# An image transformer that loads all its weights ahead, and a causal stage with a smaller mask and another order on TensorE

### What does this kernel compute?

```python
# images: 64 of 3 x 128 x 128; 16 patches of 32 x 32 each, 64 channels, 4 layers
x = _ln(patches, ln_p1_g, ln_p1_b) @ W_patch + b_patch
x = _ln(x, ln_p2_g, ln_p2_b)
x = jnp.concatenate([cls, x], axis=1) + pos            # 17 tokens an image
for i in range(DEPTH):                                 # DEPTH = 4, 4 heads of 64
    h = _ln(x, attn_ln_g[i], attn_ln_b[i])
    q, k, v = jnp.split(h @ Wqkv[i], 3, axis=-1)
    a = softmax(q k^T * scale)
    x = x + (a v) @ Wo[i] + bo[i]
    h = _ln(x, ff_ln_g[i], ff_ln_b[i])
    x = x + gelu(h @ W1[i] + b1[i]) @ W2[i] + b2[i]
x = _ln(x, ln_f_g, ln_f_b)
...
# causal attention over 64 sequences of 145 tokens, 4 heads of 16, 2 value heads, rotary positions
scores = jnp.where(causal, q k^T / 4, -1e30)
y = softmax(scores) v
x = x + y @ wo.T
```

### Which lines change?

The transformer's weights of all four layers get tiles of their own. They are loaded by 15 DMAs on the same queue directly behind the last images. In the patch stage, TensorE turns and combines them after the last image, and ScalarE copies the products around its second deviation. The transformer's loops are unrolled, without the increments of a gate semaphore in them. Its twelve tiles are cleared by GpSimd instead of VectorE.

In the causal stage the mask is built from one 29 x 29 triangle for each head, copied five times, and memsets; before, all five blocks of 145 columns were loaded. TensorE's order in a pass is changed: the turns of sequence n + 1 stand ahead of the scores of sequence n + 2.

```diff
+class VitWeights:
+    def load(self, eng, dram):
+        eng.dma_start(self.wqkv[:], dram["tok_Wqkv"].rearrange("l c n -> c l n")).then_inc(self.landed, 16)
...
+    def tensor(self, pe, ps, ident):
+        pe.wait_ge(self.landed, 16 * self.LOADS)
...
+        turn(0)
+        turn(1)
+        combine(0)
+        turn(2)
+        combine(1)
+        turn(3)
+        combine(2)
+        combine(3)
+    def scalar(self, act, ps, between):
...
+        copy_turned(0)
+        copy_turned(1)
+        between()
+        keep(0)
+        copy_turned(2)
+        keep(1)
+        copy_turned(3)
+        keep(2)
+        keep(3)
 # patch stage, sync
+        m.vit_weights.load(sp, m.dram)
         sp.wait_ge(dve_w.sem, dve_w.at("x_clear"))
 # patch stage, tensor, behind the loop over images
+        m.vit_weights.tensor(pe, ps, m.ident)
         phase_end(m, pe, ph)
 # patch stage, scalar
+        m.vit_weights.scalar(act, ps, second_deviation)
 # transformer stage, sync
-        with sp.Fori(0, DEPTH) as i:
-            sp.wait_ge(dve_s.sem, dve_s.before("x_b2_1", i))
-            sp.sem_inc(m.gate, 1)
-            at = bass.ds(i, 1)
-            sp.dma_start(wqkv[:], m.dram["tok_Wqkv"][at].rearrange("l c n -> c (l n)")).then_inc(wts.sem, 16)
...
 # transformer stage, tensor
-        with pe.Fori(0, DEPTH) as i:
-            pe.wait_ge(wts.sem, wts.at(i))
...
-            for k in range(3 * H):
-                mm = pe.transpose(ps[0:DH, k // 8, k % 8 * C:(k % 8 + 1) * C], wqkv[:, k * DH:(k + 1) * DH], m.ident[0:C, 0:C])
...
+        for i in range(DEPTH):
 # transformer stage, vector
-        for f in F2:
-            for z in (hT, tT, pr, pd, mixed, gl):
-                ins = dve.memset(z[f][:], 0.0)
...
 # transformer stage, gpsimd
+        for f in F2:
+            for z in (hT, tT):
+                ins = pool.memset(z[f][:], 0.0)
+        ins.then_inc(pool_c.mark("turned"), 1)
+        for z in (pr, pd, mixed, gl):
+            for f in F2:
+                ins = pool.memset(z[f][:], 0.0)
+        ins.then_inc(pool_c.mark("rest"), 1)
 # causal stage, sync
-            sp.dma_start(mask32[MB * h:MB * h + MB], by_query[:, h]).then_inc(wl, 16)
+            sp.dma_start(mask32[MB * h:MB * h + MB], by_query[0:MB, h, 0:MB]).then_inc(wl, 16)
 # causal stage, tensor, one_pass
                 attend(n, i)
+                if not (end and n + 1 >= NU):
+                    turn(n + 1, i)
                 if not (end and n + 2 >= NU):
                     scores(n + 2, i)
-                if not (end and n + 1 >= NU):
-                    turn(n + 1, i)
 # causal stage, vector
+        dve.memset(mask[:], 0.0)
...
+        for a, k, w, o in WIDE:
+            for j in range(a, a + k):
+                if w > MB * (j + 1):
+                    dve.memset(mask[:, START[j] + MB * (j + 1):START[j] + w], MASKED)
...
-            ins = dve.tensor_copy(group(mask, a, k, w, o), mask32[:, a:a + k, 0:w])
+            for j in range(a, a + k):
+                ins = dve.tensor_copy(mask[:, START[j] + MB * j:START[j] + MB * j + MB], mask32[:])
```

More of the change, by code:

```diff
@@ L84, in __init__, with turn, combine, copy_turned @@
         self.dram = dram
+class VitWeights:
+    DEPTH, H, DH, MLP = 4, 4, 64, 128
+    LOADS = 15
+    def __init__(self, nc, stack, whole):
+        sb = lambda n, s: stack.enter_context(nc.sbuf_tensor(n, s, F32))
+        D, H, DH, MLP = self.DEPTH, self.H, self.DH, self.MLP
+        self.wqkv, self.wo = sb("wqkv", [C, D, 3 * H * DH]), sb("wo_h", [DH, D, H, C])
+        self.w1, self.w2 = sb("w1_v", [C, D, MLP]), sb("w2_v", [MLP, D, C])
+        self.ag, self.ab = (sb(n, [2 * C, D]) for n in ("attn_g", "attn_b"))
+        self.fg, self.fb = (sb(n, [C, D]) for n in ("ff_g", "ff_b"))
+        self.b1 = sb("b1_col", [MLP, D])
+        self.bo, self.b2 = sb("bo_rows", [128, D, C]), sb("b2_rows", [128, D, C])
+        self.lfg, self.lfb = sb("ln_f_g_rows", [128, C]), sb("ln_f_b_rows", [128, C])
+        self.wT = [sb(f"wqkv_t{k}", [DH, 3 * H, C]) for k in range(2)]
+        self.wqk = sb("wq_wk", [C, D, H, C])
+        self.wvo = sb("wv_wo", [2 * C, D, H // 2, C])
+        self.landed = whole.enter_context(nc.semaphore("vit_weights_landed"))
+        self.pe = Steps(nc, whole, "vit_weights_pe", ["sums", "turned0", "turned1", "combined0", "turned2", "combined1", "turned3", "combined2", "combined3"])
+        self.act = Steps(nc, whole, "vit_weights_act", ["std", "copied0", "copied1", "std2", "kept0", "copied2", "kept1", "copied3", "kept2", "kept3"])
+    def load(self, eng, dram):
+        eng.dma_start(self.wqkv[:], dram["tok_Wqkv"].rearrange("l c n -> c l n")).then_inc(self.landed, 16)
+        eng.dma_start(self.wo[:].rearrange("d l h o -> d (l h) o"), dram["tok_Wo"].rearrange("l (h d) o -> d (l h) o", h=self.H)).then_inc(self.landed, 16)
+        eng.dma_start(self.w1[:], dram["tok_W1"].rearrange("l c n -> c l n")).then_inc(self.landed, 16)
+        eng.dma_start(self.w2[:], dram["tok_W2"].rearrange("l c n -> c l n")).then_inc(self.landed, 16)
+        for dst, name in ((self.ag[0:C], "attn_ln_g"), (self.ag[C:2 * C], "attn_ln_g"), (self.ab[0:C], "attn_ln_b"), (self.ab[C:2 * C], "attn_ln_b"),
+                          (self.fg[:], "ff_ln_g"), (self.fb[:], "ff_ln_b"), (self.b1[:], "b1")):
+            eng.dma_start(dst, dram[f"tok_{name}"].rearrange("l c -> c l"), allow_slow_non_contiguous=True).then_inc(self.landed, 16)
+        for dst, name in ((self.lfg, "ln_f_g"), (self.lfb, "ln_f_b")):
+            eng.dma_start(dst[:], dram[f"tok_{name}"].partition_broadcast(128)).then_inc(self.landed, 16)
+        for dst, name in ((self.bo, "bo"), (self.b2, "b2")):
+            eng.dma_start(dst[:].rearrange("p l c -> p (l c)"), dram[f"tok_{name}"].rearrange("l c -> (l c)").partition_broadcast(128)).then_inc(self.landed, 16)
+    def tensor(self, pe, ps, ident):
+        H, DH = self.H, self.DH
+        pe.wait_ge(self.landed, 16 * self.LOADS)
+        def turn(i):
+            if i >= 2:
+                pe.wait_ge(self.act.sem, self.act.at(f"copied{i - 2}"))
+            for k in range(3 * H):
+                mm = pe.transpose(ps[0:DH, 2 * (i % 2) + k // 8, k % 8 * C:(k % 8 + 1) * C], self.wqkv[:, i, k * DH:(k + 1) * DH], ident[0:C, 0:C])
+            mm.then_inc(self.pe.mark(f"turned{i}"), 1)
+        def combine(i):
+            wT, b = self.wT[i % 2], 4 + 2 * (i % 2)
+            pe.wait_ge(self.act.sem, self.act.at(f"copied{i}"))
+            if i >= 2:
+                pe.wait_ge(self.act.sem, self.act.at(f"kept{i - 2}"))
+            for h in range(H):
+                pe.matmul(ps[0:C, b, h * C:(h + 1) * C], wT[:, h, :], wT[:, H + h, :], start=True, stop=True)
+                mm = pe.matmul(ps[:, b + 1, h * C:(h + 1) * C], wT[:, 2 * H + h // 2 * 2:2 * H + h // 2 * 2 + 2, :].rearrange("d h c -> d (h c)"), self.wo[:, i, h, :],
+                               start=True, stop=True)
+            mm.then_inc(self.pe.mark(f"combined{i}"), 1)
+        turn(0)
[7 more added lines that the diff above has]
+    def scalar(self, act, ps, between):
+        H, DH = self.H, self.DH
+        def copy_turned(i):
+            act.wait_ge(self.pe.sem, self.pe.at(f"turned{i}"))
+            if i >= 2:
+                act.wait_ge(self.pe.sem, self.pe.at(f"combined{i - 2}"))
+            b = 2 * (i % 2)
+            act.activation(self.wT[i % 2][:, 0:8, :], ps[0:DH, b, :].rearrange("c (k o) -> c k o", o=C), ACT.Copy)
+            act.activation(self.wT[i % 2][:, 8:12, :], ps[0:DH, b + 1, 0:256].rearrange("c (k o) -> c k o", o=C), ACT.Copy).then_inc(self.act.mark(f"copied{i}"), 1)
+        def keep(i):
+            b = 4 + 2 * (i % 2)
+            act.wait_ge(self.pe.sem, self.pe.at(f"combined{i}"))
+            act.activation(self.wqk[:, i].rearrange("c h o -> c (h o)"), ps[0:C, b, 0:H * C], ACT.Copy, scale=DH ** -0.5)
+            for k in range(2):
+                rows = slice(C * k, C * k + C)
+                kept = act.activation(self.wvo[rows, i], ps[rows, b + 1, 0:H * C].rearrange("c (p h o) -> c p h o", p=H // 2, h=2)[:, :, k], ACT.Copy)
+            kept.then_inc(self.act.mark(f"kept{i}"), 1)
+        copy_turned(0)
[7 more added lines that the diff above has]
+        keep(3)
@@ L151, in patch_phase @@
     dve_s = Steps(nc, m.whole, "patch_dve", [f"{k}{s}" for s in range(2) for k in ("sq_reduced", "raw_copied", "sumsq_copied")])
-    pe_w = Steps(nc, m.whole, "patch_pe_w", ["sums"])
+    pe_w, act_f = m.vit_weights.pe, m.vit_weights.act
     dve_w = Steps(nc, m.whole, "patch_dve_w", ["ones", "gained", "ones_col", "biased", "wsum", "wbsum", "colsum", "bias", "eps", "x_clear"])
@@ L156, in patch_phase @@
     dve_f = Steps(nc, m.whole, "patch_dve_f", fin)
-    act_f = Steps(nc, m.whole, "patch_act_f", ["std", "std2"])
     def sync(sp):
@@ L235, in scalar, with second_deviation @@
         act.activation(tmp[:], var[:], ACT.Sqrt, bias=eps[:]).then_inc(act_f.mark("std"), 1)
-        act.wait_ge(dve_f.sem, dve_f.at("ss2"))
```

(107 more changed lines are left out.)

### Where does the old version spend its time?

The page is one execution under the profiler, slowest core; times in us unless marked ns, Lnnn a source line. Parts: engine busy times, 40 slices in busy tenths (PEclk is TensorE's granted clock), DMA queues, the critical chain, the costliest instruction groups (busy, mean ns, idle before and its releaser), DMA issues.

```text
span 2442.4 us, 38593 instructions
## 1 busy us (share of the span) xinstructions
PE 1781.0 (73%) x10700; PEld 1269.4 (52%) x10700; DVE 1228.4 (50%) x2358; ACT 829.8 (34%) x1797; POOL 312.6 (13%) x216
## 2 busy tenths in 40 slices
PE   6936666660546366999999997834888854899998
PEld 6935555540213234888888886413777743233332
DVE  4354353451346523566666563062888833555555
ACT  2203233230231112555555553131444421333333
POOL 0000000000000000000000000001444300755452
PEclk9998566665767656999999999965999955999999
DMA  6500000003000321111111113612000012754541
GB/s 119 103 12 1 7 0 6 6 0 99 0 0 0 76 64 46 48 51 49 49 49 49 50 49 101 216 45 50 20 19 19 10 22 54 141 121 98 122 100 38
DMA packets 162099, 128.96 MB, mean 53 GB/s; under 512 B 91952, under 2 KB 140524, under 8 KB 160556
## 3 DMA queue, kind: packets, MB, share of 16 engines
q1 hardware_dynamic: 162060, 128.50, 21.9%
HBM read 94.62 MB, written 33.56 MB: 52 GB/s over the span
## 4 chain that ended last, share of the span: by engine, by line
PE 62%; DVE 16%; issue 6%; DMA 6%; ACT 6%; SPq 4%; DVEq 0%; ACTq 0%; POOL 0%; POOLq 0%
PE banks L2382 8%; PE banks L1351 7%; PE banks L208 5%; PE banks L2395 4%; PE banks L1363 3%; PE banks L1377 3%; PE banks L1339 3%; PE banks L1804 3%; PE banks L1375 2%; PE banks L1573 2%; ACT jo_pr L1429 2%; PE banks L455 1%; DMA po_cx<-ctx_d 1%; PE banks L2110 1%; PE banks L1817 1%
## 5 line engine op out<-in xcount | busy, mean ns | idle before, releaser
L1471 DVE TENSOR_REDUCE jo_max<-banks 116x4 f32<-116x580 f32 x160 | 121.9, 762 | 199.1 <-PE banks L1351 199.1
L2514 POOL TENSOR_TENSOR ex_gz<-ex_z,ex_gate_rows 64x928 f32<-64x928 f32 x80 | 178.2, 2257 | 181.0 <-DMA ex_gate_rows<-gates_d 180.4
L2450 ACT ACTIVATE ex_silu<-banks 128x464 f32<-128x464 f32 (+2 forms) x220 | 122.5, 557 | 222.8 <-PE banks L2383 222.8
L1351 PE MATMUL banks<-jo_x,jo_q 128*116 128x290 f32 x640 | 194.9, 427 | 1.4 <-ACT jo_q L1420 0.9
L2033 POOL TENSOR_TENSOR ca_k<-ca_t 128x290 f32<-128x290 f32 x32 | 25.6, 801 | 1328.1 <-DVE ca_t L1970 1328.1
L2382 PE MATMUL banks<-ex_z,ex_wup 64*128 64x464 f32 x320 | 168.6, 608 | 7.3 <-issue 7.3
L2383 PE MATMUL banks<-ex_gz,ex_wup 64*128 64x464 f32 x320 | 168.7, 609 | 0.0
L1351 PEld LDWEIGHTS banks<-jo_x,jo_q 128*116 128x116 f32 x640 | 157.2, 279 | 9.6 <-issue 6.1
L1377 PEld LDWEIGHTS banks<-jo_v,jo_pt 128*116 128x116 f32 x1280 | 155.2, 182 | 12.8
L2491 DVE TENSOR_TENSOR ex_hid<-banks,ex_silu 128x464 f32<-128x464 f32 x160 | 101.5, 640 | 107.6 <-ACT ex_silu L2450 106.0
L1377 PE MATMUL banks<-jo_v,jo_pt 128*116 128x65 f32 x1280 | 149.2, 259 | 0.0
(11 more groups left out here) (436 smaller groups left out, 3557.3 us busy)
## 6 DMA issues: line engine op xcount, KB each, us to landing
po_cx<-ctx_d SPq DMA_DIRECT2D x64, 290.0 KB, 3.7
ex_gate_rows<-gates_d SPq DMA_DIRECT2D x20, 928.0 KB, 7.0
ctx_d<-jo_ctx SPq DMA_DIRECT2D x64, 280.0 KB
img<-in_x SPq DMA_DIRECT2D x96, 128.0 KB, 3.6
ex_gate_tail<-gates_d SPq DMA_DIRECT2D x160, 76.1 KB
jo_x<-xt_d SPq DMA_DIRECT2D x128, 36.2 KB, 2.0
ca_z<-zt_d SPq DMA_DIRECT2D x64, 72.5 KB, 2.2
ex_z<-zt_d SPq DMA_DIRECT2D x40, 116.0 KB, 2.6
```

The lines of the kernel that those rows point to most:

```text
L1351: mm = pe.matmul(ps[0:TM, 2 * u + k, 0:2 * T], q[s][:].rearrange("c s h -> c (s h)")[:, j::NJ], xs[s][:].rearrange("p f s -> p (f s)"), st ...
L1471: dve.tensor_reduce(mx[u][:].rearrange("p (j r) -> p j r", r=2), scored, X, ALU.max).then_inc(dve_sc.mark(f"max{n}"), 1)
L2450: act.activation(silu[n % 3][0:k], ps[0:k, 2 * (n % 3), 0:N], ACT.Silu).then_inc(act_s.mark(f"s{n}"), 1)
L2514: pool.tensor_tensor(gz[s][low, 2 * k:2 * k + 2].rearrange("c e (j p) -> c e j p", j=JG), z[s][low].rearrange("c (j p) -> c j p", j=JG).un ...
```

### How fast was the old version?

| | |
|---|---|
| time, median of 3 runs | 2433.72 us (2427.68 to 2434.1) |
| the profiled execution: its time, its span | 2444.19 us, 2442.4 us |
| TensorE, VectorE, ScalarE, GpSimd busy in the span | 73%, 50%, 34%, 13% |
| causal stage from 1710 to 1940 us: TensorE, VectorE, ScalarE busy | 196.28, 193.47, 103.82 of 230 us |
| TensorE's granted clock there (share of full speed) | 1.00 |
| one sequence on TensorE, start to start: attend, scores, turns | 0.45, 1.31, 0.76 us |
| a projection of two sequences | 1.24 us |

### What happened to the run time?

The kernel now needs 0.54% more time.

The changed kernel takes 2447.28 us (median of 6 runs, 2442.88 to 2450.44) against 2431.68 us for the kernel before, measured beside it (6 runs, 2427.68 to 2436.95): a ratio of 1.0054, 95% interval 1.0040 to 1.0069. It is slower by half a per cent.

The account below looks back on a forecast made before the run. No engine is full where the change acts; chains of waits bound the transformer and the causal stage's start. 77 us off less 66 for TensorE's new order and 1 for the patch tail gave 2424 us, range 2404 to 2462.

Parts of the forecast that it names:

- the strongest way to the other side: Causal loop: TensorE's idle time lowers its clock from 1.00, a sequence takes 5.3 us, about 2461 us; slower had chance 0.30.
- The gains: Transformer, its clears and the causal mask: together about 77 us off.
- Three layer ends: Transformer: second half's turns fall from about 293.3 to 278.9, about 14.5 us at each of three layer ends, 43 us.
- The first layer: Transformer's start: clears hold the first norm for 21.4 us; moving them to GpSimd takes 17 us off.
- The 4 us for a slower pace: Transformer's first norm: 4 us left for its slower pace while GpSimd clears beside it.
- The smaller mask: Causal stage's start: the mask's last 12.31 us of transfer and its slow issue go, 14 us off.
- The wait: Causal loop: turns wait for the exponential, about 4.7 us a sequence against 3.67, 66 us more over 62 sequences.
- a release of 0.3 us: Causal loop: allowed between the exponential's end and the turns, part of the 4.7 us a sequence.
- over a quarter: Causal loop: the share of time TensorE would be idle, as the condition for its clock falling from 1.00.

Follow-up runs that it names:

- the fill: The whole change plus 14, 4 and 14 small matmuls behind the attends of a pass's second, third and fourth sequence, results unread: 2393.16 us, ratio 0.9816.

### Why was the prediction wrong?

The prediction was 2424 us, 10 us faster, with a range of 2404 to 2462 and, as the strongest way to the other side, 2461 us with a lower clock in the causal loop. The time was 2447.28 us, slower by 0.54%: the forecast of the direction fell, while the range held the time.

**The main cause.** TensorE's new order in the causal stage, the turns of sequence n + 1 ahead of the scores of n + 2, costs more than all the rest gives. With that order put back in the changed kernel the time was 2354.99 us, 84.0 us less than the kernel before; with that order alone in the kernel before it was 2524.90 us, 85.9 us more. Each engine takes its steps in the order of the program (with the new order the scores at 1805.54 stand behind the turns at 1804.00 that waited 1.90 us, in the timeline above), so the swap leaves only one attend, and in every second case a projection, between a sequence's scores and its turns. VectorE's maximum and difference and ScalarE's exponential must fit there, and mostly do not: the turns of the changed kernel wait for the exponential, 63.3 us in all. With these waits, of up to 1.9 us each, the granted clock of the loop falls from 1.00 to between 0.76 and 0.83. Of the 88.1 us by which the stage grew, 32.3 are the wait and 55.8 the lower clock.

**The gains were right.** 77 us were forecast for the transformer, its clears and the mask, and 84.0 us were measured with the old order put back. Three layer ends were to give 14.5 us each, as the weights no longer stand between a layer's tokens and their turns. They did: the turns start 0.04 us behind the tokens, and a layer's period falls from 91.8 us (291.51 to 383.35) to 76.5 (176.86 to 253.39), three times 15.3 us. The first layer, without VectorE's clears ahead of its norm, gave 21 us where 17 were allowed for: its second half's turns begin 11.1 us into the stage and not 34.6, less 2.3 us by which the stage starts later. GpSimd's clear of a 128 x 2048 tile takes 1.81 us, VectorE's took 1.76. The 4 us for a slower pace were an estimate of the author's, and no run shows them. The smaller mask gave 15.9 us for 14; the issue of its four transfers, slow before with 10.60 us on SyncE, took 1.33 us.

**The wait was mis-sized.** The step was that a sequence, with its turns waiting for the exponential, takes "about 4.7 us" against 3.67, for 62 sequences 66 us more (by these figures 64 to 65). At a granted clock of 1.00, with small matmuls in the wait, a sequence took 4.40 us, and in the kernel before it took 3.89, both over 15 passes: 0.51 us for 62 sequences is 32 us, as the stage shows (298.3 against 266.0). Both ends of the difference were off. The 3.67 us was the distance of two sequences inside a pass and left out the last product of a pass of four, which the average holds. The 4.7 us allowed a release of 0.3 us (in the trace of before ScalarE's copy ends at 1806.02 and the attend that waits for it begins at 1806.35) and 0.76 us from turns to scores; the trace with the fill has 0.14 (exponential ends at 1806.96, turns at 1807.10) and 0.59 (scores' first matmul at 1807.69).

**The clock was taken for the lesser case.** This is the step that failed and turned the direction. "With TensorE idle for over a quarter of the causal loop, its granted clock falls from 1.00 there ... a sequence takes 5.3 us" was named as the way to the other side, and in kind it is what happened: 5.26 us a sequence, clock 0.76 to 0.83. The sum went by a clock of 1.00 and put this term at nothing. The lower clock costs 55.8 us, more than the wait that goes with it: with 32 small matmuls a pass in that wait, and all waits kept, the clock was 1.00, the stage took 298.3 us instead of 354.1 and the kernel 2393.16 us. The two levels of the clock stand in the timeline after: ten score matmuls take 2.23 us at a granted clock of 0.50 and 1.23 us at 1.00.

The trace of before has a clock below 1.00 beside much idle time in its transformer's stage (columns as above):

```profile
163.50:556.00 392.50, 231.97 (x1104) 190.89 (x1104) 180.51 (x278) 120.05 (x222) 12.58 (x16) 0.70 0.02 4
```

TensorE was idle there for 160.5 of 392.5 us, 41%, at 0.70, and in the causal loop for 33.7 of 230 us, 15%, at 1.00. "Over a quarter" lies between the two: 196.28 us of busy time for 59 sequences are 3.3 us each, which leave 29% of 4.7 us idle. The runs show the fall in the causal loop itself: 1.00 with the old order put back (idle for 14.6 of 100 us), 0.79 with the new order alone (17.46 of 90 us, from 1710 us), 0.83 with the whole change (19.94 of 100 us, from 1800 us), 1.00 with the new order and the fill (10.04 and 11.60 of 100 us). At which share of idle time, or length of a wait, the clock begins to fall is not shown.

**What was luck.** That the time came within 1% of the forecast and inside the range owes much to two errors that offset each other: the wait was put 34 us too high (66 for 32), the clock 56 us too low. So does the 5.3 us of the other side: it is 4.7 for the wait and 0.6 for the clock, an estimate of the author's that no row of before gives, where 4.40 and 0.86 were measured. Nor was its condition met as stated: TensorE was idle for about a fifth of the loop and not for over a quarter, since its matmuls ran longer.

**What is left.** 84 off and 88 on make 4 us, and the whole change measured 13 to 16 us slower (ratio 1.0054). The kernel before itself measured 2431.68 us in that series and 2438.99 us in the other. Stages that no change touches also differ by some us between executions: with the new order alone, and the same work ahead of it as before, the causal stage begins 9.9 us earlier in its trace (1681.48 against 1691.41). Counted from that trace the whole change is 73.8 us ahead there and not 83.8 (1607.66), and with the 88 us lost it ends 14 us slower, as measured. With the old order put back in the whole change, the stage begins at 1602.38, another 5.3 us earlier with the same work ahead of it. So the gain is known to 5 or 10 us, and a remainder of that size stays open.

### What carries over to other kernels?

When work is reordered on an engine that runs in program order, count for each result how much of the engine's own work lies between the instruction that starts its chain elsewhere and the one that waits for the end of that chain; filling one bubble (here 1.12 us for two sequences) can open a longer one (up to 1.9 us). When a change makes TensorE wait longer in a tight loop, price the loop at the lower clock as well, and do not set it aside as the lesser case without a measured reason: here it was the larger cost. The trace of before did not decide it: the transformer's stage stood at a clock of 0.70, with idle stretches as long as 15.63 us, and the causal loop, with 1.12 us, at 1.00. A change of several parts is worth splitting at once: 84 us of gain were hidden behind a swap of two steps.

### What did the runs show of the hardware?

- In this loop the clock cost more than the wait: 55.8 us against 32.3. The causal loop before had idle stretches of about 1.1 us and a clock of 1.00; after, with idle stretches of up to 1.9 us and TensorE busy for 80 to 82% of the time, the clock was 0.76 to 0.83. Matmuls whose results nothing reads, put into the wait, cut the idle stretches to a median of 0.60 us and brought back 1.00 and 54.1 us of the whole kernel. How much less filling would have done was not tried.
- Busy share hid the lower clock: TensorE was busy for 85.40 of 100 us at 1116 matmuls with the old order, and for 80.06 at 834 with the new one. The count of instructions in a stretch shows the rate, the share doesn't.
- One kind of VectorE's operations was held up beside GpSimd's clears, and others were not. The timeline of the changed kernel at the transformer's start:

```profile
165.72 1.81 POOL L717 MEMSET v_ht<- 128x2048 f32 x1 [165.27 <-ACTq L211]
...
166.58 0.96 DVE L631 TENSOR_SCALAR v_mean<-v_mean 128x8 f32<-128x8 f32 x1
167.46 1.83 POOL L717 MEMSET v_tt<- 128x2048 f32 x1
167.58 0.69 DVE L633 TENSOR_TENSOR v_cent<-vit_x,v_mean 128x512 f32<-128x512 f32 x1
...
169.23 1.80 POOL L717 MEMSET v_ht<- 128x2048 f32 x1
...
170.18 0.20 DVE L639 RECIPROCAL v_mean<-v_rstd 128x8 f32<-128x8 f32 x1 [0.46 <-ACT v_rstd L564]
...
170.97 1.80 POOL L717 MEMSET v_tt<- 128x2048 f32 x1
...
172.27 0.53 DVE L631 TENSOR_SCALAR v_mean<-v_mean 128x8 f32<-128x8 f32 x1
```

  The scaling of 8 columns took 0.96 us and ended at 167.54, when the clear beside it ended (165.72 + 1.81 = 167.53); the next such scaling took 0.53 us and ended with a clear too (172.80 and 172.77). The same line took 0.17 us without GpSimd at work. The size is not the reason: the reciprocal of the same 8 columns took 0.20 us beside a clear, as without one, and the difference over 512 columns took 0.69 us as ever. Why the scaling alone was held up is not shown.
- The old mask's load, 82.1 KB for each head to 29 partitions, moved about 20 GB/s while the stage waited for it; of the triangles, 3.3 KB for each head, the last transfer took 2.09 us instead of 12.31. While the mask alone moved (1680 to 1686 us, 20 GB/s) the mean busy share of the 16 DMA engines was 0.07, by the product about one engine's time. How a transfer is shared out among the engines is not shown.
